# Window attention with a depthwise convolution: a channel's taps on two 64x64 tiles of TensorE

### Which function is being tuned?

```python
# x (32, 256, 56, 56); 64 windows of 7x7 per image, NH = 4 heads of DH = 64 channels
x = (x - bn_mean) * g + bn_beta
xw = windows(x)                                # (B*64, 256, 7, 7)
qk = einsum('oc,bchw->bohw', w_qk, xw); v = einsum('oc,bchw->bohw', w_v, xw)
attn = softmax(einsum('bnqd,bnkd->bnqk', q, k) / 8)
x_spa = einsum('bnqk,bnkd->bnqd', attn, vh)
c3, c5, c7 = (depthwise(v, w, 'SAME') for w in (w_conv3, w_conv5, w_conv7))   # inside each 7x7 window
xc = x_spa * attn_w + c3 * c3_w + c5 * c5_w + c7 * c7_w + v
out = shortcut + einsum('oc,bchw->bohw', w_proj, unwindow(xc))
```

### What does the change do?

A channel pair's taps are no longer one block-diagonal matrix over 98 partitions, but two 49x49 matrices, at partitions 0 and 64, each used by a matmul of its own with 64 output columns. They lie densely, 49 columns per channel (a matmul also reads 15 columns of the next channel), so nothing is cleared but the last 15 columns. A group of taps is evicted in one operation over 128 partitions instead of two over 49. The result of the convolution lies at partitions 0 and 64 too, is evicted over 128 partitions instead of 98, and is transposed over 113 instead of 98; the addition after the transpose reads 49 of every 64 columns.

```diff
-        taps = sb("taps", [P, 2 * CP * T2 + P - T2], F16)
+        taps = sb("taps", [P, 2 * CP * T + DH - T], F16)
-        conv = vc[0:T2].rearrange("p (h x c y) -> p h x c y", h=2, x=NW // YW, y=YW // 2)
+        conv = vc[:].rearrange("p (h x c y) -> p h x c y", h=2, x=NW // YW, y=YW // 2)
+        tap_cols = taps[:, 0:2 * CP * T].rearrange("p (u c k) -> p u c k", u=2, c=CP)
-            return conv[:, :, :, cps], ps[0:T2, conv_banks(i)[s] + b].rearrange("p (n h x y) -> p h x n y", n=CB, h=2, y=YW // 2)
+            return conv[:, :, :, cps], ps[:, conv_banks(i)[s] + b].rearrange("p (n h x y) -> p h x n y", n=CB, h=2, y=YW // 2)
-            return (tap_cols[DH * e:DH * e + T, u, :, T * e + g * WB:T * e + g * WB + n],
-                    ps[DH * e:DH * e + T, SB + u, 0:n * P].rearrange("p (k c) -> p c k", k=n))
+            return tap_cols[:, u, :, g * WB:g * WB + n], ps[:, SB + u, 0:n * P].rearrange("p (k c) -> p c k", k=n)
...
+            nc.gpsimd.memset(taps[:, 2 * CP * T:], 0.0).then_inc(pads_zero, 1)
-            pool.wait_ge(bn_ready, 1)
-            clear_taps(DVE_CLEARS + ACT_CLEARS, half_way)
             merge_taps()
-            clear_taps(half_way, TAP_WORDS)
@@ build_taps @@
-                            to = ps[DH * e:DH * e + T, SB + u, (k % WB) * P:(k % WB + 1) * P]
+                            to = ps[DH * e:DH * (e + 1), SB + u, (k % WB) * P:(k % WB + 1) * P]
+                            at = (b * G2 + WS - 1 - a) * WS
+                            m = nc.tensor.matmul(to.rearrange("p (o d) -> p o d", d=DH), xc_flat[0:T, at:at + DH],
@@ convolve_bank @@
-                        at = (u * CP + cp) * T2
-                        to = ps[:, first + b, n8 * NW:(n8 + 1) * NW].rearrange("p (h x y) -> p x h y", h=2, y=YW // 2)
-                        m = nc.tensor.matmul(to, taps[:, at:at + P],
-                                             vq[:, v, :, cp].rearrange("p x (h y) -> p x h y", h=2), start=(n == 0), stop=(n == NP - 1))
+                        at = (u * CP + cp) * T
+                        for e in range(2):
+                            to = ps[DH * e:DH * (e + 1), first + b, n8 * NW:(n8 + 1) * NW]
+                            m = nc.tensor.matmul(to.rearrange("p (h x y) -> p x h y", h=2, y=YW // 2),
+                                                 taps[DH * e:DH * e + T, at:at + DH],
+                                                 vq[DH * e:DH * e + T, v, :, cp].rearrange("p x (h y) -> p x h y", h=2),
+                                                 start=(n == 0), stop=(n == NP - 1))
@@ transpose_conv @@
-                    m = nc.tensor.transpose(ps[:, CTB[r % 2] + j // WB, j % WB * T2:(j % WB + 1) * T2],
-                                            conv[:, y // 2, x, :, y % 2], ident[0:T2, 0:T2])
+                    at = j % WB * P
+                    m = nc.tensor.transpose(ps[:, CTB[r % 2] + j // WB, at:at + DH + T],
+                                            conv[0:DH + T, y // 2, x, :, y % 2], ident[0:DH + T, 0:DH + T])
@@ combine @@
-                        o, ps[:, CTB[r % 2] + b, 0:WB * T2].rearrange("p (j e q) -> p e j q", j=WB, e=2), o,
+                        o, ps[:, CTB[r % 2] + b].rearrange("p (j e q) -> p e j q", j=WB, e=2)[:, :, :, 0:T], o,
@@ ScalarE, and VectorE alike @@
-            nc.scalar.copy(taps_f32[:, DVE_CLEARS:DVE_CLEARS + ACT_CLEARS],
-                           zero[:].broadcast_to([P, ACT_CLEARS])).then_inc(taps_zero, 1)
-                for e in range(2):
-                    m = nc.scalar.copy(*tap_part(g, 0, e))
-                m.then_inc(taps_hi, 1)
+                nc.scalar.copy(*tap_part(g, 0)).then_inc(taps_hi, 1)
```

More of the change, by code:

```diff
@@ L155, in window_attention_block @@
         weff_ready = sem("weff_ready")
-        taps_zero = sem("taps_cleared")
         weff_t_done = sem("weff_transposed")
@@ L277, in conv_part, with tap_part @@
             cps = slice((2 * s + b) * CB, (2 * s + b + 1) * CB)
-            return conv[:, :, :, cps], ps[0:T2, conv_banks(i)[s] + b].rearrange("p (n h x y) -> p h x n y", n=CB, h=2, y=YW // 2)
-        def tap_part(g, u, e):
+            return conv[:, :, :, cps], ps[:, conv_banks(i)[s] + b].rearrange("p (n h x y) -> p h x n y", n=CB, h=2, y=YW // 2)
+        def tap_part(g, u):
             n = min(WB, T - g * WB)
-            return (tap_cols[DH * e:DH * e + T, u, :, T * e + g * WB:T * e + g * WB + n],
-                    ps[DH * e:DH * e + T, SB + u, 0:n * P].rearrange("p (k c) -> p c k", k=n))
+            return tap_cols[:, u, :, g * WB:g * WB + n], ps[:, SB + u, 0:n * P].rearrange("p (k c) -> p c k", k=n)
         TAPS_BY_ROW = (0, 0, 2, 4, 6, 8, 10, 12, TAP_GROUPS)
@@ L504, in build_taps @@
                         for e in range(2):
-                            to = ps[DH * e:DH * e + T, SB + u, (k % WB) * P:(k % WB + 1) * P]
-                            m = nc.tensor.matmul(to.rearrange("p (o d) -> p o d", d=DH),
-                                                 shift[:, b, WS - 1 - a:2 * WS - 1 - a].rearrange("p a b -> p (a b)"),
+                            to = ps[DH * e:DH * (e + 1), SB + u, (k % WB) * P:(k % WB + 1) * P]
+                            at = (b * G2 + WS - 1 - a) * WS
+                            m = nc.tensor.matmul(to.rearrange("p (o d) -> p o d", d=DH), xc_flat[0:T, at:at + DH],
                                                  weff[:, u, :, e], start=True, stop=True)
@@ L665, in _ @@
                 nc.tensor.transpose(ps[:, OB, 0:P], ident[:], ident[:])
-            pe.wait_ge(pads_zero, 4)
+            pe.wait_ge(pads_zero, 5)
             for half in range(2):
@@ L815, in _ @@
             nc.scalar.copy(shift, shift_f32).then_inc(shift_ready, 1)
-            act.wait_ge(pads_zero, 4)
+            act.wait_ge(pads_zero, 5)
             qk_high(0, 0, (0, 1))
@@ L833, in _ @@
                         qk_high(i, r, (0, 1))
-                    if i == 0 and r == 1:
-                        act.wait_ge(taps_zero, 4)
                     if r < N1 and (ahead or r + 2 < N1):
@@ L892, in _ @@
             nc.vector.tensor_tensor(vare, var, consts[:, 0], ALU.add).then_inc(var_ready, 1)
-            nc.vector.memset(taps_f32[:, 0:DVE_CLEARS], 0.0).then_inc(taps_zero, 1)
             dve.wait_ge(root_ready, 1)
@@ L1000, in read_taps @@
                 dve.wait_ge(taps_done, g + 1)
-                for e in range(2):
-                    m = nc.vector.tensor_copy(*tap_part(g, 1, e))
-                m.then_inc(taps_lo, 1)
+                nc.vector.tensor_copy(*tap_part(g, 1)).then_inc(taps_lo, 1)
             weights_low(0)
@@ L1019, in _ @@
                         qk_low(i, r, (0, 1))
-                    if i == 0 and r == 1:
-                        dve.wait_ge(taps_zero, 4)
                     for g in taps_here[0:1]:
```

### Where does the old version spend its time?

The page is one execution under the profiler, slowest core; times in us unless marked ns, Lnnn a source line. Parts: engine busy times, 40 slices in busy tenths (PEclk is TensorE's granted clock), DMA queues, the critical chain, the costliest instruction groups (busy, mean ns, idle before and its releaser), DMA issues.

```text
span 545.3 us, 26992 instructions; the slowest of 8 cores (533.3 to 545.3 us)
## 1 busy us (share of the span) xinstructions
PE 492.9 (90%) x12386; PEld 375.8 (69%) x12386; DVE 361.3 (66%) x673; ACT 325.1 (60%) x582; POOL 264.1 (48%) x275
## 2 busy tenths in 40 slices
PE   5799999999899899997899899986998989997894
PEld 4566776779766677677875666765975676777872
DVE  5587877752796676672697666662399667663695
ACT  7688888853434687773453668763452677762530
POOL 7545555550345467563246446754054575652131
PEclk9788888887888999999999989999899999997998
DMA  7434332533032446546005444657003353473007
GB/s 184 138 67 76 67 76 50 54 65 119 2 118 40 75 94 94 143 82 160 4 28 129 69 101 77 139 102 156 6 2 119 42 67 56 101 130 53 2 1 237
DMA packets 99522, 45.36 MB, mean 83 GB/s; under 512 B 70224, under 2 KB 99024, under 8 KB 99408
## 3 DMA queue, kind: packets, MB, share of 16 engines
q1 hardware_dynamic: 99408, 43.62, 38.6%
HBM read 13.99 MB, written 12.85 MB: 49 GB/s over the span
## 4 chain that ended last, share of the span: by engine, by line
PE 64%; DVE 14%; issue 7%; POOL 7%; ACT 4%; DMA 2%; SPq 0%; ACTq 0%; DVEq 0%
PE ps L526 21%; PE ps L539 14%; PE ps L614 9%; PE ps L587 7%; PE ps L655 6%; DVE xb L996 5%; PE ps L564 4%; DVE O L981 3%; POOL xn L442 2%; PE ps L633 2%; POOL xn L438 2%; DVE mx L949 2%; POOL ph L453 2%; DVE xc L989 1%; PE ps L506 1%
## 5 line engine op out<-in xcount | busy, mean ns | idle before, releaser
L526 PE MATMUL ps<-xn,wqk 128*128 128x392 f16 x768 | 150.9, 348 | 6.8 <-POOL xn L442 5.6
L447 POOL TENSOR_TENSOR Pn<-Pn,rs 128x392 f32<-128x392 f32 x64 | 53.8, 859 | 134.8 <-DVE rs L963 134.7
L526 PEld LDWEIGHTS ps<-xn,wqk 128*128 128x128 f16 x768 | 71.5, 99 | 64.7 <-POOL xn L442 6.4
L460 POOL TENSOR_TENSOR xc<-O,xc 128x392 f16<-128x392 f32 x47 | 43.2, 935 | 120.6 <-ACT xc L799 120.6
L539 PE MATMUL ps<-wv,xn 128*64 128x128 f16 x3072 | 99.3, 228 | 0.7 <-issue 0.7
L539 PEld LDWEIGHTS ps<-wv,xn 128*64 128x64 f16 x3072 | 93.1, 115 | 9.5 <-issue 8.1
L655 PE MATMUL ps<-xc,wp 128*128 128x392 f16 x384 | 72.3, 340 | 7.0 <-DVE xb L996 4.8
L770 ACT ACTIVATE Pn<-Pn 128x392 f32<-128x392 f32 x64 | 34.4, 538 | 63.2 <-DVE Pn L954 63.2
L906 DVE SCALAR_TENSOR_TENSOR vc<-ps,vc 128x512 f16<-128x512 f32 x64 | 44.1, 691 | 41.2 <-ACT vc L764 41.1
L744 ACT ACTIVATE xf<-xb,bna 128x392 f32<-128x392 f32 x64 | 69.2, 1091 | 0.9 <-DMA xb<-in_x 0.9
L906 DVE SCALAR_TENSOR_TENSOR q<-ps,q 128x392 f16<-128x392 f32 x64 | 34.8, 565 | 47.2 <-ACT q L755 46.9
(11 more groups left out here) (72 smaller groups left out, 620.6 us busy)
## 6 DMA issues: line engine op xcount, KB each, us to landing
out_x<-xb SPq DMA_DIRECT2D x12, 784.0 KB, 4.8
xb<-in_x SPq DMA_DIRECT2D x8, 784.0 KB, 7.6
xb<-in_x SPq DMA_DIRECT2D x6, 448.0 KB, 3.7
xb<-in_x SPq DMA_DIRECT2D x6, 336.0 KB, 3.4
out_x<-xb SPq DMA_DIRECT2D x2, 980.0 KB, 5.7
xb<-in_x SPq DMA_DIRECT2D x2, 588.0 KB, 9.1
out_x<-xb SPq DMA_DIRECT2D x2, 588.0 KB, 4.4
pt<-ph SPq DMA_TRANSPOSE x64, 4.2
```

Source lines behind the costliest of these rows:

```text
L447: nc.gpsimd.tensor_tensor(Pw[:, b], Pw[:, b], rs[:, b].unsqueeze(2).broadcast_to([P, N2, T]), ALU.mult).then_inc(p_ready, 1)
L460: nc.gpsimd.tensor_tensor(xc[:, 1, r % 2, :, t], O[:, :, r, t], xc[:, 0, r % 2, :, t], ALU.subtract).then_inc(xc_lo, 1)
L526: m = nc.tensor.matmul(tokens(qk_parts(0, g)[1]), wqk[:, u, kc, h * P:(h + 1) * P], xn[:, v, r % 2, kc, :, 0:T], start=(n == 0 and kc == 0 ...
```

### What were the times without the change?

| | |
|---|---|
| median of 3 runs | 548.95 us (547.1 to 554.06) |
| profiled execution | 547.11 us, span of its slowest core 545.3 us |
| spans of the 8 cores | 533.3 to 545.3 us |
| granted TensorE clock | 0.926 on the slowest core, 0.934 to 0.985 on the others |
| busy share | TensorE 90%, VectorE 66%, ScalarE 60%, GpSimd 48% |
| chain that ended last | TensorE 64%, VectorE 14%, issue 7%, GpSimd 7%, ScalarE 4% |

### What was predicted before the run?

The prediction took TensorE to bound the kernel where the change acts, busy 83.4 of 87.0 us. Pairs -3, transposes +4, evictions -2 and instruction stalls +4 summed to +3 us on 549: 552 us, range 539 to 568.

### What happened to the run time?

Run time went up by 6.8%.

The changed kernel takes 591.79 us (median of 4 runs, 584.64 to 595.07), the kernel before, run beside it, 551.5 us (547.1 to 556.2). The ratio is 1.068, with a 95% interval of 1.061 to 1.076: 7% slower. Some executions of either kernel run a few per cent longer, with one half of the chip at a lower clock, and the ratios here compare the others, so they differ a little from the quotient of the medians.

The account below looks back on a forecast made before the run.

Parts of the forecast that it names:

- TensorE bounds the kernel, evictions wait for it, and halving the tap evictions gives 2 us: From 23 to 110 us TensorE idles only 3.6 us, so halving ScalarE's and VectorE's tap evictions counts -2 us.
- The two narrow matmuls overlap, and a pair costs 27 to 29.5 ns, -3 us: Convolution: two 64x64 matmuls overlap, saving 0 to 2.5 ns, 1536 times: 0 to -4 us, likeliest -3.
- The 30 to 34 ns: Convolution, slow side: 15 to 17 ns a matmul as in attention, +1 to +7 us, with stalls 565 us; slower 0.26.
- The 8 ns: Convolution: small tiles can be issued every 8 ns, read from 24 score matmuls in 0.38 us.
- Transposes grow with their columns, +4 us on the path: Transposes of 113 columns instead of 98: +20 ns each from 135 ns, 256 times, +5 us, of which +4 counted.
- TensorE runs out of instructions more often, 3 to 10 us, likeliest +4: Convolution, already stalled on "issue" for 0.68 us: twice the instructions at half the spacing add 3 to 10 us over four images.
- one stall of 0.68 us: Convolution before the change: its "issue" stall, cited when expecting 3 to 10 us more, likeliest +4.

### Why was the prediction wrong?

The prediction was 552 us, 539 to 568, most likely no change. Measured: 591.8 us against 551.5, a ratio of 1.068 (1.061 to 1.076).

**The main cause.** The change replaces each of the 1536 convolution matmuls by two half as wide, and the burst then needs twice the instructions in the time that it had. TensorE's instructions arrive in blocks of 256 (128 weight loads and matmuls), and in no trace here did these blocks start less than 3.2 us apart, which is 25 ns for a matmul. Before, a convolution matmul took 29.5 ns: just slower than its instructions came. After, one is done in 16 ns at full clock, so over a burst of 960 TensorE uses up its stock and then waits at the edge of each block. On one core the four convolution stages grew from 74 to 118 us, of the span's growth from 534 to 587 us: 23 us more idle, nearly all without a semaphore to blame, and 21 us more busy. Of the busy time about 4 us are the narrow pair's own 32 ns against 29.5 at full clock; the rest, an estimate of 17 us, came with the granted clock, which went from 0.93 to 0.75 in these stages.

What each run showed of this:

- With the two narrow matmuls merged into a wide one, and all the rest of the change kept, the kernel took 552.5 us (0.989 of before, 0.972 to 1.007): the split is the whole loss.
- With the kernel before left as it was, but each convolution matmul issued as two of 32 columns, it took 589.1 us (1.077). Twice the matmuls lose as much with wide tiles, but 32 of the 41 us that its stages lost on one core are TensorE busy at a wide matmul's own 25 ns, and only 9 us idling.
- With 72 of 192 window columns left to stream for each channel and tile in the changed kernel it still took 596.5 us, most of its convolution at half clock, where a narrow matmul takes 27 ns by itself.

- With the load of the next image moved out of the convolution stage, and nothing else changed, two stalls in the v projection fell from 2.6 and 3.4 us to 0.9 us each, and the kernel took 581.2 us (1.049, 1.037 to 1.062): where the blocks come sooner, TensorE stands still for less.

So it is the number of matmuls that costs, not what they stream. That the supply makes the idle part rests on the last run and on the trace, where the stalls end 2.2 to 3.8 us after a block's start and lie 128 matmuls or a multiple of it apart. No run took away the 3.2 us between blocks.

Point by point:

- *TensorE bounds the kernel, evictions wait for it, and halving the tap evictions gives 2 us.* Right for the convolution, where TensorE waited 0.7 us for evictions. In the first image it was not quite so: TensorE waited 6.4, 4.5 and 1.7 us for tap evictions on three cores, and with the evictions halved (43.2 to 20.6 us of ScalarE and VectorE) these waits were gone. It bought nothing all the same: everything outside the convolution and output stages took 341 to 343 us before and 341 to 347 after on the three cores, as "issue" idling in the first image's rows rose from 7 to 15 us and from 10 to 14 on two of the three cores (on the third it went from 13 to 12).
- *The two narrow matmuls overlap, and a pair costs 27 to 29.5 ns, -3 us.* The overlap was right, the price too low. At full clock 90 of them took 1.63 us: less one length of 0.2 us that is 16 ns each and 32 ns a pair, 2.5 ns more than before and +4 us in all. The 30 to 34 ns that the prediction held possible on its slow side was the right figure. The 8 ns was read from the scores, which use all four 64x64 tiles; the diagonal uses two.
- *Transposes grow with their columns, +4 us on the path.* Wrong in its reason. At full clock eight transposes over 113 columns take 1.10 us, over 98 they took 1.08. The time that they did gain (34.0 to 39.1 us busy on one core) came with the low clock that the convolution leaves behind: the first 24 take 4.38 us instead of 3.09.
- *TensorE runs out of instructions more often, 3 to 10 us, likeliest +4.* This is the step that failed. The mechanism was the right one; its size was guessed from one stall of 0.68 us instead of worked out. On one core this idling in the convolution stages went from 4 to 29 us, +25 where +4 was counted. The trace of before had what was needed: 98 instruction packets of 16 KB, never closer than 3.3 us. A stage of 960 matmuls at 26 to 30 ns (blocks 3.3 to 3.8 us apart) is 25 to 29 us; on one core the stages measured 25.4 to 26.5 us with the image load moved away, and 26.5 to 31.9 with it.
- *Left out: the load that shares the DMA engines.* The second half of the next image is loaded in this stage, and an instruction packet came 7.5 us after the one before it. With that load issued later, in the output stage, the ratio to the kernel before was 1.049 instead of 1.068.
- *Left out: the clock.* No term stood for it, and it brought an estimated 17 us on one core. In the second image it fell to half (1.2 GHz) behind a stall of 2.6 us, came back within the stage, and fell again behind one of 1.5 us. The stalls are not all of it: in the last image's stage it stayed at half for 17.1 to 20.5 us on all eight cores with narrow tiles, and for 3.4 to 10.2 us with as many wide matmuls of 32 columns, which had stalls too; and in the run with 4 of 64 columns in two passes it stayed at half through 576 narrow matmuls without a gap.

What stays open is how the 44 us of one core divide between supply and clock, and how much of the low clock comes from the stalls and how much from the narrow tiles. Supply and clock overlap: at half clock a narrow matmul takes about 27 ns (576 of them in 15.52 us, without a gap), as long as its instructions need, so TensorE waits less when it is slow. No run issued narrow matmuls at the old number of instructions, which would show what they do to the clock when nothing stalls; with a third of them left out (2048 instead of 3072) the kernel took 578.1 us (1.053, 1.043 to 1.063), with 38 ns for an unpaired matmul where the clock was low.

### What carries over to other kernels?

Before splitting a matmul into smaller ones, divide: matmuls of the longest dense burst, 128 to a block, against the closest spacing of instruction packets in the trace (3.2 us here, so 25 ns for each weight load and matmul). A burst that already runs at 29.5 ns a matmul had no room for twice the instructions here, whatever the array could do; the small matmuls of this kernel's scores and attention (8 and 15 ns) stand in short bursts of 24 to 96 between longer ones. "Issue" idling at every 128th matmul, with every engine and semaphore innocent, is the sign of it, and a bulk load in such a burst made it worse. Then look at the granted clock: here narrow tiles kept it at half longer than wide ones did.

### What did the runs show of the hardware?

- Instruction blocks: 16 KB, mostly 0.9 to 1.3 us on a DMA engine, but on all cores in every run's trace at least 3.2 us from one start to the next; 7.5 us during one image load. In the changed kernel TensorE resumed 2.2 to 3.8 us after the start of a block.
- Changing between 64x64 and 128x128 tiles is dear: starts lie 100 to 120 ns apart at a change, against 30 ns from one wide matmul to the next. In the kernel before with three 64x64 matmuls of 4 columns put ahead of each three wide ones, six took 0.40 us instead of 0.09 for the wide three, and with 256 changes an image the kernel took 762 us.
- Two 64x64 tiles on the diagonal, in turn: 16 ns a matmul at full clock, 27 at half, with 64 columns. A wide matmul: 29.5 and 53 ns with 64 columns, 25 and 27 ns with 32.
- The granted clock fell to half in long runs of narrow matmuls with few columns (0.59 over a stage with 4 to 64 columns, with no gap in the 576 matmuls) and with tiles switching (0.50 for tens of us, TensorE busy all the time by the records), not only after idling. With wide matmuls of 32 columns it was 0.88 in that stage.
- f32 transposes over 98 and over 113 columns take nearly the same time at full clock: eight take 1.08 and 1.10 us, with starts mostly 120 ns apart in both. At half clock the starts lie 165 and 188 ns apart.
